# Interaction tower on one core: the last three steps in six units of 128 rows, dense sums ahead of the z copy, layers of the unit before between transposes and first contraction

## The chip, the cores and the metric

The kernel runs on one core of a Trainium2 chip. The metric is the device time of one execution in microseconds (us). The engines work side by side, each from its own list of instructions, and wait for each other through semaphores: TensorE (PE; its weight loads are shown apart as PEld), VectorE (DVE), ScalarE (ACT), GpSimd (POOL) and SyncE (SP), which here only issues DMA transfers. TensorE writes to PSUM, eight banks of 128 x 512 float32; the other memory is SBUF.

## What is computed

For each of 2048 rows, 16 embedding rows of 16 numbers are gathered from 16 tables, an interaction with 39 fields `r_x0` is formed, and three dense layers follow (shortened from the reference):

```python
e = jnp.stack([tbl_0[ids[:, 0]], ..., tbl_15[ids[:, 15]]], axis=1)      # 2048 x 16 x 16
A = jnp.repeat(r_x0, 16, axis=1)                                         # 39 fields, each 16 times
Bm = jnp.repeat(e, 39, axis=2).reshape(b, 16 * 39, 16)
z = jnp.einsum('bnh,bnd,nk,khd,kd->bkh', A, Bm, alpha, w, hv[..., 0]).reshape(b, 256)
h = jnp.concatenate([z, dense_ctx], axis=1)                              # 256 + 16
h = jnp.maximum(h @ W_top1 + b_top1, 0.0)                                # 272 -> 512
h = jnp.maximum(h @ W_top2 + b_top2, 0.0)                                # 512 -> 256
y = h @ W_top3                                                           # 256 -> 1
```

## The kernel before

The 2048 rows are worked through in 8 steps of 256 (`STEPS`, `W`); the last step is split into two halves of 128 rows. `UNITS` (L93) lists the resulting 9 units as (step, offset, width): units 0 to 6 are steps 0 to 6, units 7 and 8 the halves of step 7; `LAST` is 8.

Before unit 0 there is a set-up of some 62 us: six small tables are looked up with one-hot matrices, the weights `c_all` of the contraction are built from alpha, w and hv, and `dense_ctx` with its rows of the first weight matrix is split into bf16 parts (`dense_parts`, ready at the semaphore `dense_ready`).

GpSimd (L309 to L326) issues 160 indirect DMAs, one for each of ten large tables and each group of 128 rows, in the order of the rows; a group of 128 rows has 10 gathers, a step 20. Up to step 6 a step's gathers count on one semaphore (`gathered[s]`); step 7's first half counts on `gathered[7]`, its second half on three semaphores for three groups of tables (`gathered_last`, 4, 5 and 1 tables).

For each unit u, TensorE runs these helpers; what follows on ScalarE and VectorE is named with them:

- `transpose_e` (L546): waits for the gathers and transposes the gathered rows into a PSUM bank of the scratch ring; ScalarE copies them to `e_t` (L387, L388). The last unit does it in three parts (`transpose_last`, L556), one for each group of tables.
- `spread_e(u, c)` (L563), c = 0, 1, 2: spreads the embedding columns over the partitions with selection matrices into the banks `e_rep`.
- VectorE then forms five products of x and spread embeddings for each unit (L483 to L497; two from c = 0, two from c = 1, one from c = 2) into four buffers `piece`. In the first units it also transposes x for a later step (`transpose_x`, L430).
- `contract(k, u)` (L585), k = 0 to 4: multiplies product k with `c_all` and adds it up in the bank `zp`. After the fifth, ScalarE copies the sum to `z` (`copy_z`, L376).
- `first_layer(g, u)` (L600), g = 0, 1: half of the 512 outputs each. For each 128 outputs, two bf16 matrix products with `dense_parts` (L608, L609: the dense sums), then four instructions with z (L611). ScalarE adds the bias and cuts at zero (L394, L395) into `h1`.
- `second_layer` (L614), 16 instructions, then L398, L399 on ScalarE; `third_layer` (L625), 4 instructions, then ScalarE's copy of y (L405) and the transfer out (L407).

A matrix product in float32 shows as two instructions in the trace, so a first layer of one unit has 16 with z (and 8 in bf16), a second layer 16, a contraction of one product 16.

The order on TensorE is written out by hand (L651 to L692): the layers of unit u - 1 are woven into unit u. In units 1 to 3 and 7 the order is transposes, first_layer(0), three spreads, first_layer(1), contractions 0 and 1, second layer, contractions 2 and 3, third layer, contraction 4. In units 4, 5 and 6 (`FIRST_LAYER_FIRST`) both halves of the first layer stand ahead of the transposes. Four PSUM banks (`sc`) serve transposes and layers in turn: `USES` (L120) is the order of use, the n-th use takes bank n modulo 4, and `fill` (L505) waits until the use four before has been emptied. ScalarE empties them in the same order (L417 to L421).

SyncE (L238 to L306) loads x, stores it transposed to DRAM, and loads it back spread over the partitions (`load_x`, three loads of 1 MB of SBUF writes a step, two buffers). The loads for step s wait for the products of step s - 2 (L301).

Of the kernel before, what the change touches and what calls it, by code (L numbers as in the profile page):

```python
# [11 lines left out]
P = 128  # L12
B = 2048
# [79 lines left out]
UNITS = [(s, 0, W) for s in range(STEPS - 1)] + [(STEPS - 1, 0, P), (STEPS - 1, P, P)]  # L93
LAST = len(UNITS) - 1

# [7 lines left out]
FIRST_LAYER_FIRST = (4, 5, 6)  # L103


def uses_of(u):
    layers = [(name, u - 1) for name in ("a0", "a1", "b")] if u > 0 else []
    y = [("y", u - 1)] if u > 0 else []
    if u < LAST:
        if u in FIRST_LAYER_FIRST:  # L110
            return layers[:2] + [("eT", u)] + layers[2:] + y
        return [("eT", u)] + layers + y
    if u == LAST:
        a0, a1, b = layers
        return [("e0", u), a0, ("e1", u), a1, b, ("e2", u)] + y
    return layers + y

USES = [use for u in range(LAST + 2) for use in uses_of(u)]  # L120


def interaction_tower(nc, T, out):
    with ExitStack() as ctx:
# [84 lines left out]
        gathered = [sem(f"gathered{s}") for s in range(STEPS)]  # L209
# [28 lines left out]
        def _(sp):  # L238
# [58 lines left out]
            for s in range(2, STEPS):  # L297

                sp.wait_ge(x_t_out[s % 2], 16 * X_GROUPS * (s // 2 + 1))
                for c in range(3):  # L300
                    sp.wait_ge(prod_ready, NPIECE * (s - 2) + min(2 * (c + 1), NPIECE))  # L301
                    load_x(c, s)
# [6 lines left out]
        def _(pool):  # L309
# [7 lines left out]
            for g in range(last):  # L317
                if g == 0:
                    pool.wait_ge(ids_in[0], 16)
                if g == SUB:  # L320
                    pool.wait_ge(ids_in[1], 16)
                for t in GATHERED:
                    gather(g, t, gathered[g // SUB])
# [5 lines left out]
        def _(act):  # L329
# [87 lines left out]
            for u in range(LAST + 2):  # L417
                if u > 0:
                    copy_z(u - 1)
                for name, of in uses_of(u):  # L420
                    empty(name, of)  # L421
# [82 lines left out]
        def _(pe):  # L504
# [41 lines left out]
            def transpose_e(u):  # L546
                s, at, wd = UNITS[u]
                pe.wait_ge(gathered[s], 16 * len(GATHERED) * (wd // P))
                dst, full = fill("eT", u)
                for w in range(2):  # L550
                    for j in range(wd // P):
                        ins = nc.tensor.transpose(dst[0:E_ROWS[w], w * W + j * P:w * W + (j + 1) * P],  # L552
                                                  e_nat[:, SUB * s + j, E_COL0[w]:E_COL0[w] + E_ROWS[w]], ident)
# [46 lines left out]
            def first_layer(g, u):  # L600
                s, at, wd = UNITS[u]
                dst, full = fill(f"a{g}", u)
                pe.wait_ge(z_ready, u + 1)
                b = slice(s * W + at, s * W + at + wd)
                for mm in range(2):
                    part, cols = slice(mm * W, mm * W + wd), slice((2 * g + mm) * P, (2 * g + mm + 1) * P)
                    w_at = B + (2 * g + mm) * P
                    nc.tensor.matmul(dst[:, part], dense_parts[:, w_at:w_at + P], dense_parts[:, b], start=True, stop=False)  # L608
                    nc.tensor.matmul(dst[:, part], dense_parts[LOW, N1 + w_at:N1 + w_at + P], dense_parts[LOW, b], start=False, stop=False)  # L609
                    for a in range(2):  # L610
                        ins = nc.tensor.matmul(dst[:, part], w1[:, a, cols], z[:, a, 0:wd], start=False, stop=a == 1)  # L611
                ins.then_inc(full, 1)
# [38 lines left out]
            for u in range(LAST):  # L651
                if u == 1:
                    pe.wait_ge(mlp_in, 32)
                    pe.wait_ge(dense_ready, 3)
                if u in FIRST_LAYER_FIRST:
                    first_layer(0, u - 1)
                    first_layer(1, u - 1)
                transpose_e(u)
                if u > 0 and u not in FIRST_LAYER_FIRST:
                    first_layer(0, u - 1)  # L660
                for c in range(3):
                    spread_e(u, c)
                if u > 0 and u not in FIRST_LAYER_FIRST:
                    first_layer(1, u - 1)
# [119 lines left out]
```

## Time and profile before

| | us |
|---|---|
| time, median of 3 runs | 245.18 (243.57 to 246.38) |
| the profiled execution | 245.71 |
| its span, first to last instruction | 243.8 |
| TensorE busy (1658 matrix products) | 198.5 |
| GpSimd busy (160 gathers) | 158.5 |
| VectorE busy | 151.0 |
| ScalarE busy | 54.7 |
| mean granted clock of TensorE, of full speed | 0.979 |

All times within the profiled execution count from the span's start. Matrix products are pipelined and their ends are modelled, so distances between starts say more than the sum of durations. An engine's idle time is put down to what released it; "issue" means that the profile shows no releaser.

### The profile page before, as it was taken

What the parts mean: (1) busy time and instruction counts of PE and PEld (TensorE: products, weight loads), DVE (VectorE), ACT (ScalarE), POOL (GpSimd) and SP (SyncE); (2) the same over time, 40 slices, a digit from 0 to 9 for tenths busy, and PEclk for the clock granted to TensorE, in tenths of its full rate; (3) what the DMA queues carried; (4) which work ended last, traced back from release to release, by engine and by line L of the source; (5) the groups of instructions that cost most, each with busy time, mean ns of one, the idle gap of its engine ahead of it and who ended that gap; (6) DMA issues with size and microseconds to landing.
All of it is one profiled execution on the core that took longest, in us unless ns stands there. A gap on an engine that the chain in (4) does not pass through costs nothing.

```text
span 243.8 us, 4004 instructions
## 1 busy us (share of the span) xinstructions
PE 198.5 (81%) x1658; PEld 127.7 (52%) x1658; DVE 151.0 (62%) x148; ACT 54.7 (22%) x125; POOL 158.7 (65%) x164
## 2 busy tenths in 40 slices
PE   0039899997668999996699886988698679999985
PEld 0017365863423675673377454646365454775754
DVE  3459999999599595595059507931970394440720
ACT  2300372371201113112111230113012203123222
POOL 3787777878777777777777777777777777400000
PEclk9999999999988999999599999999999999999999
DMA  5999999794911989999898399269988000000000
GB/s 156 248 332 391 296 408 300 155 339 156 269 46 37 242 281 336 206 350 265 182 417 163 59 264 285 46 123 334 209 313 199 7 9 6 8 0 3 0 3 0
DMA packets 36483, 45.34 MB, mean 186 GB/s; under 512 B 26633, under 2 KB 29938, under 8 KB 33138
## 3 DMA queue, kind: packets, MB, share of 16 engines
q1 hardware_dynamic: 31328, 43.76, 58.9%
q0 software_dynamic: 5120, 1.32, 5.3%
q8 instruction: 13, 0.21, 0.4%
q14 instruction: 4, 0.03, 0.0%
q10 hardware_dynamic: 18, 0.01, 0.0%
HBM read 39.80 MB, written 5.28 MB: 185 GB/s over the span
## 4 chain that ended last, share of the span: by engine, by line
POOL 55%; issue 24%; PE 15%; DVE 3%; ACT 1%; DMA 1%; SPq 0%; ACTq 0%
POOL e_nat L312 55%; PE bank L621 4%; PE bank L611 4%; PE bank L595 3%; DVE prod L496 3%; PE bank L582 1%; PE bank L630 1%; PE bank L609 1%; DMA ids<-in_ids_dram 1%; ACT z L379 1%; PE bank L608 1%; ACT y L405 0%; SPq L259 0%; ACT h L399 0%; ACT h L394 0%
## 5 line engine op out<-in xcount | busy, mean ns | idle before, releaser
L312 POOL DMA_INDIRECT e_nat<-in_tbl_dram,ids x160 | 158.5, 991 | 51.3 <-issue 48.5
L496 DVE TENSOR_TENSOR prod<-x_odd,bank 128x2048 f32<-128x2048 f32 (+1 forms) x25 | 44.9, 1855 | 41.9 <-issue 32.7
L496 DVE TENSOR_TENSOR prod<-x_even,bank 128x2048 f32<-128x2048 f32 x20 | 44.3, 2282 | 30.6 <-issue 28.0
L595 PE MATMUL bank<-prod,c_all 128*32 128x256 f32 (+1 forms) x720 | 45.8, 368 | 10.2 <-DVE prod L496 10.2
L523 PE MATMUL bank<-late,small_parts 125*64 125x512 bf16 x216 | 36.2, 402 | 17.9 <-DVE late L473 17.5
L611 PE MATMUL bank<-z,late 128*128 128x256 f32 (+1 forms) x144 | 38.8, 394 | 0.0
L473 DVE TENSOR_SCALAR late<-x_odd,const 125x2048 bf16<-125x2048 f16 x54 | 36.3, 744 | 2.6 <-DMA x_odd<-idx 2.6
L523 PEld LDWEIGHTS bank<-late,small_parts 125*64 125x64 bf16 x216 | 20.5, 114 | 32.3 <-issue 17.7
L595 PEld LDWEIGHTS bank<-prod,c_all 128*32 128x32 f32 x720 | 21.6, 110 | 29.0 <-DVE prod L496 13.2
L621 PE MATMUL bank<-h,late 128*128 128x256 f32 (+1 forms) x144 | 30.3, 362 | 0.3 <-ACT h L395 0.3
L621 PEld LDWEIGHTS bank<-h,late 128*128 128x128 f32 x144 | 24.5, 190 | 5.9 <-issue 2.9
L611 PEld LDWEIGHTS bank<-z,late 128*128 128x128 f32 x144 | 24.1, 196 | 5.8 <-issue 0.4
L582 PE MATMUL bank<-e_t,sel_e 80*128 80x256 f32 (+4 forms) x72 | 19.9, 366 | 2.7 <-ACT e_t L387 2.7
L394 ACT ACTIVATE h<-bank,vectors 128x256 f32<-128x256 f32 (+1 forms) x18 | 8.1, 451 | 51.6 <-PE bank L611 51.6
L398 ACT ACTIVATE h<-bank,vectors 128x256 f32<-128x256 f32 (+1 forms) x9 | 4.1, 452 | 54.5 <-PE bank L621 54.5
L582 PEld LDWEIGHTS bank<-e_t,sel_e 112*128 112x128 f32 (+2 forms) x72 | 11.1, 190 | 5.1 <-issue 2.9
L582 PE MATMUL bank<-oh_t,sel_o 128*128 128x256 bf16 (+1 forms) x63 | 13.5, 261 | 0.0
L608 PE MATMUL bank<-dense_parts 128*128 128x256 bf16 (+1 forms) x36 | 9.7, 268 | 4.6 <-ACT z L379 4.6
L438 DVE STREAM_TRANSPOSE x_t<-x_nat 128x512 f32<-128x512 f32 x16 | 11.0, 685 | 2.2 <-DMA x_nat<-in_r_x_dram 2.2
L552 PE MATMUL bank<-const,e_nat 128*80 128x128 f32 (+1 forms) x30 | 5.2, 298 | 6.9 <-DMA e_nat<-in_tbl_dram,ids 4.7
L609 PE MATMUL bank<-dense_parts 32*128 32x256 bf16 (+1 forms) x36 | 9.8, 272 | 0.0
L340 ACT ACTIVATE oh_t<-bank 128x512 bf16<-128x512 f32 x12 | 6.2, 602 | 15.8 <-PE bank L523 15.8
(46 smaller groups left out, 109.3 us busy)
## 6 DMA issues: line engine op xcount, KB each, us to landing
x_even<-x_by_f SPq DMA_DIRECT2D x12, 1024.0 KB, 10.6
x_odd<-x_by_f SPq DMA_DIRECT2D x12, 1024.0 KB, 10.4
x_by_f<-x_t SPq DMA_DIRECT2D x32, 160.0 KB, 4.9
x_nat<-in_r_x_dram SPq DMA_DIRECT2D x8, 624.0 KB, 5.5
x_odd<-idx SPq DMA_DIRECT2D x6, 512.0 KB, 7.1
e_nat<-in_tbl_dram,ids POOLq DMA_INDIRECT x160, 4.7
prod<-n_dense_and_weights_dram SPq DMA_DIRECT2D x1, 1536.0 KB, 8.7
prod<-in_sel_a_dram SPq DMA_DIRECT2D x1, 1280.0 KB, 11.2
```

Of the source, the lines that this page charges most:

```text
L312: nc.gpsimd.indirect_dma_start(e_nat[:, g, n * D:(n + 1) * D], None, T[f"tbl_{t}"], bass.IndirectOffsetOnAxis(ap=ids[:, g, t:t + 1], axis= ...
L394: nc.scalar.activation(h1[:, m, 0:wd], src[:, 0:wd], ACT.Relu, bias=b1[:, m:m + 1])
L438: nc.vector.transpose(x_t[u][:, 0:16, :, j], x_nat[u][:, j, 0:4 * P].rearrange("p (c r a) -> p c a r", c=2, a=2)).then_inc(x_turned[u], 1)
L473: nc.vector.tensor_scalar(onehot[n % NOH][0:VP, :], idx[DENSE.index(t)][0:VP, :], vocab_row[0:VP, row:row + 1], None, ALU.is_equal).then_i ...
L496: nc.vector.tensor_tensor(piece[n % NPR][:, 0:HALF_H * wd].rearrange("p (h n) -> p h n", n=wd), x, e, ALU.mult).then_inc(prod_ready, 1)
L523: ins = nc.tensor.matmul(bank[g][64 * side:64 * side + 64, :], parts, onehot[n % NOH][0:VP, g * 512:(g + 1) * 512], start=c == 0, stop=c = ...
L582: ins = nc.tensor.matmul(e_rep[c][:, l * W:l * W + wd], sel, e, start=n == 0, stop=n == len(terms) - 1)
L595: ins = nc.tensor.matmul(zp[32 * q:32 * q + 32, half * W:half * W + wd], c_all[:, k, pair, :], piece[n % NPR][:, pair * wd:(pair + 1) * wd ...
L608: nc.tensor.matmul(dst[:, part], dense_parts[:, w_at:w_at + P], dense_parts[:, b], start=True, stop=False)
L609: nc.tensor.matmul(dst[:, part], dense_parts[LOW, N1 + w_at:N1 + w_at + P], dense_parts[LOW, b], start=False, stop=False)
L611: ins = nc.tensor.matmul(dst[:, part], w1[:, a, cols], z[:, a, 0:wd], start=False, stop=a == 1)
L621: ins = nc.tensor.matmul(dst[:, m * W:m * W + wd], w2[:, c, m * P:(m + 1) * P], h1[:, c, 0:wd], start=c == 0, stop=c == N1 // P - 1)
```

## The change

`UNITS` becomes 11 units: steps 0 to 4 whole, and steps 5, 6 and 7 in halves of 128 rows (units 5 to 10, `LAST` is 10). The gathers keep their order; each unit now has its own semaphore. `transpose_e` takes the offset of the half into account, and SyncE's wait for the products of step s - 2 takes the last unit of that step.

The first layer is cut in two: `dense_layer(g, u)` issues the two bf16 products for each 128 outputs, and stands in unit u itself, for g = 0 after contraction 2 and for g = 1 after contraction 4; it takes the scratch bank. `first_layer(g, u)` now only adds the products with z to that bank, and stands in the next unit.

The order in each unit is now: first_layer(0) of the unit before, transposes, first_layer(1), spreads 0 and 1, second layer, spread 2, contraction 0, third layer, contractions 1 and 2, dense_layer(0), contractions 3 and 4, dense_layer(1). In the last unit transpose_last(0) and (1) stand ahead of the first layer of the unit before. `FIRST_LAYER_FIRST` is gone. ScalarE's order, `emptied_in`, is now apart from the order in which banks are filled, `uses_of`. The waits for `mlp_in` and `dense_ready` move from the loop into the helpers.

```diff
@@ -90,8 +90,10 @@
 ALPHA_AFTER, C_AFTER = LAST_OF_PAIR[0], LAST_OF_PAIR[1]
 
 
-UNITS = [(s, 0, W) for s in range(STEPS - 1)] + [(STEPS - 1, 0, P), (STEPS - 1, P, P)]
+WHOLE = 5
+UNITS = [(s, 0, W) for s in range(WHOLE)] + [(s, at, P) for s in range(WHOLE, STEPS) for at in (0, P)]
 LAST = len(UNITS) - 1
+LAST_UNIT_OF = [max(u for u, unit in enumerate(UNITS) if unit[0] == s) for s in range(STEPS)]
 
 LAST_GATHERS = [[2, 3, 6, 13], [7, 8, 10, 11, 12], [14]]
 LAST_ROWS = [4 * D, E_ROWS[1], E_ROWS[0]]
@@ -100,24 +102,29 @@
 
 
 
-FIRST_LAYER_FIRST = (4, 5, 6)
-
 
 def uses_of(u):
-    layers = [(name, u - 1) for name in ("a0", "a1", "b")] if u > 0 else []
-    y = [("y", u - 1)] if u > 0 else []
+    layers = [("b", u - 1), ("y", u - 1)] if u > 0 else []
     if u < LAST:
-        if u in FIRST_LAYER_FIRST:
-            return layers[:2] + [("eT", u)] + layers[2:] + y
-        return [("eT", u)] + layers + y
+        return [("eT", u)] + layers + [("a0", u), ("a1", u)]
     if u == LAST:
-        a0, a1, b = layers
-        return [("e0", u), a0, ("e1", u), a1, b, ("e2", u)] + y
-    return layers + y
-
+        return [("e0", u), ("e1", u)] + layers + [("e2", u), ("a0", u), ("a1", u)]
+    return layers
 
 
 USES = [use for u in range(LAST + 2) for use in uses_of(u)]
+
+
+
+def emptied_in(u):
+    if u == 0:
+        return [("eT", u)]
+    a0, a1, b, y = [(name, u - 1) for name in ("a0", "a1", "b", "y")]
+    if u < LAST:
+        return [a0, ("eT", u), a1, b, y]
+    if u == LAST:
+        return [("e0", u), ("e1", u), a0, a1, b, y, ("e2", u)]
+    return [a0, a1, b, y]
 
 
 def interaction_tower(nc, T, out):
@@ -206,7 +213,7 @@
         x_turned = [sem(f"x_turned{u}") for u in range(2)]
         x_t_out = [sem(f"x_t_out{u}") for u in range(2)]
         x_in = [[sem(f"x{c}_in{u}") for u in range(2)] for c in range(3)]
-        gathered = [sem(f"gathered{s}") for s in range(STEPS)]
+        gathered = [sem(f"gathered{u}") for u in range(LAST)]
         gathered_last = [sem(f"gathered_last{c}") for c in range(3)]
         dense_in, dense_cast, dense_left, dense_ready = sem("dense_in"), sem("dense_cast"), sem("dense_left"), sem("dense_ready")
         small_hi, small_left, small_mid, small_lo = (sem(n) for n in ("small_hi", "small_left", "small_mid", "small_lo"))
@@ -298,7 +305,7 @@
 
                 sp.wait_ge(x_t_out[s % 2], 16 * X_GROUPS * (s // 2 + 1))
                 for c in range(3):
-                    sp.wait_ge(prod_ready, NPIECE * (s - 2) + min(2 * (c + 1), NPIECE))
+                    sp.wait_ge(prod_ready, NPIECE * LAST_UNIT_OF[s - 2] + min(2 * (c + 1), NPIECE))
                     load_x(c, s)
                 if s + 2 < STEPS:
                     store_x_t(s + 2)
@@ -314,13 +321,12 @@
                     bass.IndirectOffsetOnAxis(ap=ids[:, g, t:t + 1], axis=0)).then_inc(landed, 16)
 
             last = STEPS * SUB - 1
-            for g in range(last):
-                if g == 0:
-                    pool.wait_ge(ids_in[0], 16)
-                if g == SUB:
-                    pool.wait_ge(ids_in[1], 16)
-                for t in GATHERED:
-                    gather(g, t, gathered[g // SUB])
+            for u, (s, at, wd) in enumerate(UNITS[:LAST]):
+                if s < 2 and at == 0:
+                    pool.wait_ge(ids_in[s], 16)
+                for j in range(wd // P):
+                    for t in GATHERED:
+                        gather(SUB * s + at // P + j, t, gathered[u])
             for c, tables in enumerate(LAST_GATHERS):
                 for t in tables:
                     gather(last, t, gathered_last[c])
@@ -417,7 +423,7 @@
             for u in range(LAST + 2):
                 if u > 0:
                     copy_z(u - 1)
-                for name, of in uses_of(u):
+                for name, of in emptied_in(u):
                     empty(name, of)
             for v in range(2):
                 act.wait_ge(y_out[v], 16 * ((LAST + 2 - v) // 2))
@@ -545,12 +551,12 @@
 
             def transpose_e(u):
                 s, at, wd = UNITS[u]
-                pe.wait_ge(gathered[s], 16 * len(GATHERED) * (wd // P))
+                pe.wait_ge(gathered[u], 16 * len(GATHERED) * (wd // P))
                 dst, full = fill("eT", u)
                 for w in range(2):
                     for j in range(wd // P):
                         ins = nc.tensor.transpose(dst[0:E_ROWS[w], w * W + j * P:w * W + (j + 1) * P],
-                                                  e_nat[:, SUB * s + j, E_COL0[w]:E_COL0[w] + E_ROWS[w]], ident)
+                                                  e_nat[:, SUB * s + at // P + j, E_COL0[w]:E_COL0[w] + E_ROWS[w]], ident)
                 ins.then_inc(full, 1)
 
             def transpose_last(c):
@@ -597,19 +603,31 @@
                                                start=k == 0 and half == 0, stop=k == NPIECE - 1 and half == 1)
                 ins.then_inc(contracted, 1)
 
-            def first_layer(g, u):
+            def dense_layer(g, u):
+
                 s, at, wd = UNITS[u]
                 dst, full = fill(f"a{g}", u)
-                pe.wait_ge(z_ready, u + 1)
+                if u == 0:
+                    pe.wait_ge(dense_ready, 3)
                 b = slice(s * W + at, s * W + at + wd)
                 for mm in range(2):
-                    part, cols = slice(mm * W, mm * W + wd), slice((2 * g + mm) * P, (2 * g + mm + 1) * P)
-                    w_at = B + (2 * g + mm) * P
-                    nc.tensor.matmul(dst[:, part], dense_parts[:, w_at:w_at + P], dense_parts[:, b], start=True, stop=False)
+                    part, w_at = slice(mm * W, mm * W + wd), B + (2 * g + mm) * P
+
+                    nc.tensor.matmul(dst[:, part], dense_parts[:, w_at:w_at + P], dense_parts[:, b], start=mm == 0, stop=False)
                     nc.tensor.matmul(dst[:, part], dense_parts[LOW, N1 + w_at:N1 + w_at + P], dense_parts[LOW, b], start=False, stop=False)
+
+            def first_layer(g, u):
+                wd = UNITS[u][2]
+                k, before = scratch(f"a{g}", u)
+                pe.wait_ge(z_ready, u + 1)
+                if u == 0:
+                    pe.wait_ge(mlp_in, 32)
+                for mm in range(2):
+                    cols = slice((2 * g + mm) * P, (2 * g + mm + 1) * P)
                     for a in range(2):
-                        ins = nc.tensor.matmul(dst[:, part], w1[:, a, cols], z[:, a, 0:wd], start=False, stop=a == 1)
-                ins.then_inc(full, 1)
+                        ins = nc.tensor.matmul(sc[k][:, mm * W:mm * W + wd], w1[:, a, cols], z[:, a, 0:wd],
+                                               start=False, stop=mm == 1 and a == 1)
+                ins.then_inc(sc_full[k], 1)
 
             def second_layer(u):
                 wd = UNITS[u][2]
@@ -648,44 +666,46 @@
             pe.wait_ge(oh_kept, 4 * NPAIR)
 
             pe.wait_ge(c_ready, 4)
-            for u in range(LAST):
-                if u == 1:
-                    pe.wait_ge(mlp_in, 32)
-                    pe.wait_ge(dense_ready, 3)
-                if u in FIRST_LAYER_FIRST:
+            def unit(u):
+                if u > 0:
                     first_layer(0, u - 1)
+                transpose_e(u)
+                if u > 0:
                     first_layer(1, u - 1)
-                transpose_e(u)
-                if u > 0 and u not in FIRST_LAYER_FIRST:
-                    first_layer(0, u - 1)
-                for c in range(3):
-                    spread_e(u, c)
-                if u > 0 and u not in FIRST_LAYER_FIRST:
-                    first_layer(1, u - 1)
-                contract(0, u)
-                contract(1, u)
+                spread_e(u, 0)
+                spread_e(u, 1)
                 if u > 0:
                     second_layer(u - 1)
-                contract(2, u)
-                contract(3, u)
+                spread_e(u, 2)
+                contract(0, u)
                 if u > 0:
                     third_layer(u - 1)
+                contract(1, u)
+                contract(2, u)
+                dense_layer(0, u)
+                contract(3, u)
                 contract(4, u)
+                dense_layer(1, u)
+
+            for u in range(LAST):
+                unit(u)
             transpose_last(0)
+            transpose_last(1)
             first_layer(0, LAST - 1)
+            first_layer(1, LAST - 1)
             spread_e(LAST, 0)
-            transpose_last(1)
-            first_layer(1, LAST - 1)
+            second_layer(LAST - 1)
             spread_e(LAST, 1)
             contract(0, LAST)
-            second_layer(LAST - 1)
+            third_layer(LAST - 1)
             contract(1, LAST)
             transpose_last(2)
             contract(2, LAST)
             spread_e(LAST, 2)
-            third_layer(LAST - 1)
+            dense_layer(0, LAST)
             contract(3, LAST)
             contract(4, LAST)
+            dense_layer(1, LAST)
             first_layer(0, LAST)
             first_layer(1, LAST)
             second_layer(LAST)
```

## Rows read from the trace of the kernel before

**Rows 1.** The page: busy time, share of the span and instructions of each engine.

```profile
PE 198.5 (81%) x1658; PEld 127.7 (52%) x1658; DVE 151.0 (62%) x148; ACT 54.7 (22%) x125; POOL 158.7 (65%) x164
```

**Rows 2.** Table of stretches: length, busy time of each engine, granted clock, DMA share, GB/s.

```profile
117.70:123.00 5.30, 5.25 (x15) 3.30 (x16) 0.00 (x0) 0.65 (x2) 3.95 (x5) 0.50 0.76 204
...
166.90:190.20 23.30, 18.84 (x146) 11.69 (x144) 11.08 (x5) 4.84 (x12) 17.82 (x19) 1.00 0.85 243
...
221.20:234.10 12.90, 11.90 (x145) 8.69 (x144) 5.93 (x5) 3.28 (x12) 0.00 (x0) 1.00 0.01 3
```

**Rows 3.** Timeline of unit 4: start, us, engine, line, operation, tiles, count, [idle before].

```profile
144.65 0.60 PE L552 MATMUL bank<-const,e_nat 128*80 128x128 f32 x4
...
146.10 0.67 PE L582 MATMUL bank<-e_t,sel_e 80*128 80x256 f32 x2 [0.85 <-ACT e_t L387]
...
147.74 11.08 DVE L496 TENSOR_TENSOR prod<-x_even,bank 128x2048 f32<-128x2048 f32 x5 [10.14 <-issue]
...
161.40 0.27 PE L608 MATMUL bank<-dense_parts 128*128 128x256 bf16 x1 [0.83 <-ACT z L379]
...
166.92 0.60 PE L552 MATMUL bank<-const,e_nat 128*80 128x128 f32 x4
```

**Rows 4.** Timeline: two waits for gathers, and two gathers on GpSimd.

```profile
117.75 1.07 PE L552 MATMUL bank<-const,e_nat 128*80 128x128 f32 x4 [3.86 <-DMA e_nat<-in_tbl_dram,ids]
...
184.36 0.95 POOL L312 DMA_INDIRECT e_nat<-in_tbl_dram,ids  x1 [0.30 <-issue]
...
190.22 0.63 PE L552 MATMUL bank<-const,e_nat 128*80 128x128 f32 x4 [0.88 <-DMA e_nat<-in_tbl_dram,ids]
...
209.34 0.94 POOL L312 DMA_INDIRECT e_nat<-in_tbl_dram,ids  x1 [0.30 <-issue]
```

**Rows 5.** DMA issues: tiles, queue, count, KB, us to landing (first: 132 to 136 us).

```profile
e_nat<-in_tbl_dram,ids POOLq DMA_INDIRECT x4, 2.3
...
x_odd<-x_by_f SPq DMA_DIRECT2D x12, 1024.0 KB, 10.4
```

**Rows 6.** Timeline: first layer of unit 0, products of unit 2.

```profile
77.58 0.28 PE L608 MATMUL bank<-dense_parts 128*128 128x256 bf16 x1 [0.15 <-ACT z L379]
...
100.51 11.08 DVE L496 TENSOR_TENSOR prod<-x_even,bank 128x2048 f32<-128x2048 f32 x5 [5.91 <-issue]
```

**Rows 7.** Timeline: work on 128 rows, and a second layer on 256 and on 128.

```profile
209.47 0.39 PE L582 MATMUL bank<-e_t,sel_e 80*128 80x128 f32 x2
...
210.46 5.74 DVE L496 TENSOR_TENSOR prod<-x_odd,bank 128x1024 f32<-128x1024 f32 x5 [6.32 <-issue]
...
211.21 0.27 PE L608 MATMUL bank<-dense_parts 128*128 128x256 bf16 x1
...
214.06 1.08 PE L595 MATMUL bank<-prod,c_all 128*32 128x128 f32 x32
...
215.07 3.72 PE L621 MATMUL bank<-h,late 128*128 128x256 f32 x16
...
222.91 0.22 PE L608 MATMUL bank<-dense_parts 128*128 128x128 bf16 x1
...
223.22 0.71 PE L611 MATMUL bank<-z,late 128*128 128x128 f32 x4
...
228.13 2.05 PE L621 MATMUL bank<-h,late 128*128 128x128 f32 x16
```

**Rows 8.** Timeline of the last unit: transposes, products, z copy.

```profile
221.20 0.30 PE L561 MATMUL bank<-const,e_nat 128*64 128x128 f32 x1
...
225.29 4.79 DVE L496 TENSOR_TENSOR prod<-x_odd,bank 128x1024 f32<-128x1024 f32 x4 [9.09 <-PE bank L582]
...
230.69 0.31 PE L561 MATMUL bank<-const,e_nat 128*80 128x128 f32 x1
...
232.14 1.22 DVE L496 TENSOR_TENSOR prod<-x_odd,bank 128x1024 f32<-128x1024 f32 x1 [2.07 <-issue]
...
234.13 0.38 ACT L379 ACTIVATE z<-bank 128x256 f32<-128x256 f32 x1 [1.25 <-PE bank L595]
```

## Prediction

> **What bounds the kernel now.** I read the page's busy shares first. No engine is full: TensorE 81%, GpSimd 65%, VectorE 62% [rows 1]. An average over unlike stages says little, so the next view is the table of stretches. Inside one whole unit late in the run (166.9 to 190.2) TensorE computes for 18.8 us out of 23.3, VectorE for 11.1, at a granted clock of 1.00 [rows 2]: nothing is saturated there, so that stretch is set by a chain that passes from engine to engine. The timeline shows the chain. In unit 4 the transposes start at 144.65, the first spread at 146.10 (after 0.85 of waiting for the e_t copy), the five products at 147.74 for 11.08. The first layer can start only at 161.40, after the last contraction and the z copy, and runs to 166.92, where the transposes of unit 5 start [rows 3]. That is 22.3 us a unit: 3.1 + 11.1 + 2.6 + 5.5. While the first layer runs VectorE has nothing, and while the products run TensorE mostly waits.
>
> The second limit is the gathers. GpSimd issues them back to back: number 140 starts at 184.36, number 160 at 209.34 [rows 4], so one every 1.25 us, 12.5 for 128 rows, 25 for a step. Counting back, number 80 starts at 109.4, 100 at 134.4, 110 at 146.9, 120 at 159.4, 150 at 196.8, 159 at 208.1. Twice TensorE waits for them: until 117.75 for number 80 (8.3 us after its issue, after 3.86 of idling) and until 190.22 for number 140 (5.9 after) [rows 4]. In quiet stretches landing takes 2.3 us [rows 5]. So step 6 begins at 190.2 with two steps of work left, against a last gather that has landed by about 212. The run ends 32 us after that. The backlog is what can be removed.
>
> **The change, part by part.** *Early units (whole).* Unit 0's z is ready at 77.58 as before [rows 6]: dense_layer(1, 0) fills the time of its copy. From there the new order is first_layer(0), transposes, first_layer(1), spread, products. I price the 16 matrix products of a whole first layer without its dense sums by the 16 of a whole second layer, 3.7 us, so 1.85 a half [rows 7]. Transposes take 0.65, spread to first product 1.6 (146.10 to 147.74), products 11.08 [rows 3], and from the last product to the next first layer 1.9; the bounds of that are 1.3 (the last unit: product ends at 233.36, the z copy at 234.13 plus 0.38 plus 0.15 [rows 8]) and 2.6 (unit 4, where the third layer stood in between [rows 3]). I lean to the last unit, since third_layer now comes after contraction 0. The chain is then 1.85 + 0.65 + 1.85 + 1.6 + 11.1 + 1.9 = 18.9 a unit. Products of unit 1 start at 77.6 + 5.9 = 83.5, of unit 2 at 102.4 (before 100.51 [rows 6]), and the transposes of unit 3 could start at 102.4 + 11.1 + 1.9 + 1.85 = 117.3. That is 1.9 us lost, covered by the gather that lands at 117.75; uncovered, it would cost just that.
>
> *Units 3 and 4.* From 117.75, products start 4.1 later (0.65 + 1.85 + 1.6), at 121.9 (before 124.92: the half first layer with dense sums is gone from in front of them, and so probably is the long idle time that preceded it). Unit 4's transposes are then free at 121.9 + 11.1 + 1.9 + 1.85 = 136.7. Gather 100 lands between 134.4 + 2.3 = 136.7 and 134.4 + 8.3 = 142.7; x stores now fall beside it, but no x load does until unit 3's products are through, so I take 138. Products at 142.1, unit 5's transposes at 142.1 + 14.85 = 156.9 (before 166.92). Gather 110 has landed by 146.9 + 8.3 = 155.2 at the latest.
>
> *Half units.* TensorE's work in one, from rows of the same width: first layer 2.05 (as the 16 products of a half second layer), second 2.05, third 0.5 (4 of 16), transposes 0.4 (2 of 16 and their drain), spread 1.74 (209.47 to 211.21), five contractions 2.5 (two take 214.06 to 215.07), dense sums 4 x 0.31 = 1.24 (222.91 to 223.22) [rows 7]. Sum 10.5. The chain through VectorE: 1.03 + 0.4 + 1.03 + 1.0 (209.47 to 210.46) + 5.74 + 1.3 [rows 7, 8] = 10.5. Both limits meet, so I add 0.3 of friction: 10.8. Unit 5 carries unit 4's whole layers: 0.4 + 1.85 + 1.74 + 3.7 + 0.9 + 2.5 + 1.24 + 1.03 = 13.4. Transposes: unit 6 at 170.3, unit 7 at 181.1, unit 8 at 191.9, unit 9 at 202.7, transpose_last(0) at 213.5 (before 221.20 [rows 8]). Against these stand the gathers 120, 130, 140 and 150, landed at 161.7 to 167.7, 174.2 to 180.2, 190.2 (as observed) and 199.1 to 205.1 (the early end, since no load of x is left by then); of the last rows, numbers 159 and 160, at 210.4 and 211.6. So TensorE, not the gathers, is the bound, by a hair. A step costs 21.6 in halves against 18.9 whole: the split alone buys nothing; it pays because the chain it replaces took 22.3 and because the last step needs only half a step's work behind its last gathers.
>
> *What costs nothing, and its cover.* The dense sums (4 x 0.31 a half unit) move from behind z into the z copy and between contractions; they are in the 10.5. The banks of a0 and a1 are now held from one unit into the next, but with four banks each use takes the one freed four uses earlier: always emptied in the unit before. On ScalarE the e_t copy comes after a0's two activations; it still ends before first_layer(1) does. The wait for dense_ready moves into unit 0, where VectorE's third product waits for it already. The same 160 gathers are issued in the same order. SyncE's loads of x for step 7 now wait for unit 6's products: those end near 170.3 + 2.4 + 5.7 = 178.4, three loads of 10.4 each side by side [rows 5] land by 192 or so, needed at 205 (202.7 + 2.4). What is new: first_layer, second_layer and third_layer of the unit before now queue behind each transpose's gather wait, and in the last unit behind transpose_last(1). That wait has 3.1 us to spare (213.5 against 210.4).
>
> *Tail.* Before: transpose_last(0) at 221.20, first product at 225.29, the fifth at 232.14 after 2.07 of waiting for the late spread, z copy at 234.13, end 243.8 [rows 8]. After: to the first product 0.5 + 2.05 + 1.0 = 3.6. To the fifth 5.5 (4.9 if nothing waits, 6.85 as before; the second layer still stands before spread 1, but transpose_last(2), at 230.69 before [rows 8], comes sooner). Then 1.22, 0.77 to the z copy, and 9.67 - 1.24 = 8.4 to the end, without the dense sums. Sum 19.5, before 22.6.
>
> End 213.5 + 19.5 = 233.0, 10.8 below 243.8. The profiled execution took 245.71 (1.9 around its span), so 234.9; the median of the runs, 245.18, is 0.5 below it: 234.4, rounded to 234.5.
>
> **The clock.** After the idle time before 117.75 the granted clock read 0.50 (the 1.2 GHz level) from 117.7 to 123.0 [rows 2], and four transposes took 1.07 instead of 0.60 [rows 3, 4], a factor of 1.8. From 221.2 to 234.1, work of half width, it read 1.00 (2.4 GHz) [rows 2]. On that row I price the half units at the full clock. The Trainium skill's page "TensorE: Matmul & The Clock Gate", section "HAM oscillation — how this bites in real kernels", speaks against this change: short groups of matmuls on few columns, each ended by a wait for a DMA, fall back to the slow clock in every wait, and it advises against such loops. By that rule the last rival below would hold; the half-width stretch of this trace does not show it, but there the gathers had long landed.
>
> **Rivals.**
> - *Friction.* The half units have no slack, since TensorE's work and the chain are equally long; a few semaphore waits more and each takes the gathers' 12.5. Then four of them cost 4 x 1.7 = 6.8 more: 241. For it: the fine interleaving. Against it: in the half-width stretch of before TensorE was busy for 11.9 of 12.9 us [rows 2].
> - *No net gain.* Second layer and products don't overlap at half width because the activations sit between: 10.5 + 2.05 + some 1.5 of waits = 14 a half unit, 4 x 3.2 = 13 more: 247, within 1%.
> - *Slower, by the clock.* If TensorE catches up with the gathers, it waits before every transpose. Should the clock fall to 1.2 GHz each time and stay, a half unit takes 10.5 x 1.8 = 18.7, 7.9 more than 10.8. Four and the tail: about 270. It decides from 1.7 such half units on (13.4 us). For it: 117.7 to 123.0. Against it: the sum leaves TensorE hardly any idle time.
> - *Faster than forecast.* transpose_last(1) can't come before 210.4; with 19.2 behind it the end is at 229.6 at the earliest, 231 as a median.
>
> **How the numbers follow.** Forecast, 231 to 238 (its own range: gather 100 landing up to 3 late, friction of 0.2 either way): 0.66. Friction, 238 to 242: 0.18. Faster than 231: 0.05. No net gain: 0.07. Slower by the clock: 0.04. The range 231 to 241 holds the forecast and most of the friction, 0.82. About 1% is what a measurement of this kernel can tell from no change: faster 0.66 + 0.18 + 0.05 = 0.89, same 0.07, slower 0.04.
>
> **What would show it.** Right: transposes of unit 5 near 157 and of unit 9 near 203, half units 10.5 to 11.3 apart, transpose_last(0) near 213, some 19.5 from there to the end, granted clock 1.00 from 160 on. Wrong: unit 4's transposes after 141, idle time of TensorE ahead of transposes 6 to 9, half units of 12 or more, products of the first half waiting for the spread by over 1 us, a clock of 0.50 in a half unit.

## The result, and the profile after

The changed kernel takes 230.58 us (median of 6 runs, 229.84 to 231.52), beside 245.32 of the kernel before: a ratio of 0.9399, interval 0.9354 to 0.9445, or 14.7 us less. The forecast was 234.5 in a range of 231 to 241. The direction, the cause and the order of size held; the gain was under-estimated by 4 us, and the time lies just below the range. All ratios are of the fast executions; seven of the ten of the first experiment below were slower ones, its trace (span 242.7, the fast ones 238 to 240) among them.

The profiled execution took 229.84, its span 228.0. The page's busy shares, as in [rows 1]:

```profile
PE 196.0 (86%) x1940; PEld 138.1 (61%) x1940; DVE 151.8 (67%) x158; ACT 58.0 (25%) x145; POOL 157.6 (69%) x164
```

TensorE has 282 more matrix products than before and yet 2.5 us less of busy time, in a span 15.8 us shorter. The table of stretches, from transposes to transposes (whole units 3 and 4, units 5 to 8; columns as in [rows 2]):

```profile
116.70:136.50 19.80, 18.05 (x147) 11.93 (x145) 12.68 (x9) 4.86 (x12) 14.93 (x17) 1.00 0.90 251
136.50:155.10 18.60, 17.89 (x146) 12.10 (x147) 12.68 (x9) 3.30 (x8) 14.03 (x16) 1.00 0.72 198
155.10:168.20 13.10, 12.93 (x144) 10.51 (x143) 5.83 (x5) 3.60 (x10) 9.86 (x11) 1.00 0.97 270
168.20:178.40 10.20, 10.20 (x145) 8.65 (x144) 5.74 (x5) 2.85 (x10) 7.66 (x9) 1.00 0.52 175
178.40:188.60 10.20, 10.20 (x145) 8.65 (x144) 5.74 (x5) 2.85 (x10) 7.76 (x9) 1.00 0.62 162
188.60:198.90 10.30, 10.30 (x145) 8.61 (x143) 5.74 (x5) 2.85 (x10) 7.86 (x9) 1.00 0.10 10
```

A whole unit, 23.3 in [rows 2], now takes 18.6; a half unit takes 10.2, with TensorE busy in all of it, at the full clock. A part of the gain is the clock: in the trace of before, the wait that ended at 117.75 was followed by 5.25 us of TensorE work at 0.50 [rows 2, 4], some 2.3 us of loss by the factor of 1.8 of the transposes (an estimate); unit 3 of the changed kernel neither waits nor slows.

Where the chain of [rows 3] had 5.5 us of first layer behind the z copy, one half unit of after shows this in the timeline:

```profile
178.41 0.38 PE L558 MATMUL bank<-const,e_nat 128*80 128x128 f32 x2
...
180.60 5.74 DVE L502 TENSOR_TENSOR prod<-x_even,bank 128x1024 f32<-128x1024 f32 x5 [4.45 <-issue]
...
181.01 2.00 PE L639 MATMUL bank<-h,late 128*128 128x128 f32 x16
182.85 0.39 PE L588 MATMUL bank<-e_t,const 80*128 80x128 f32 x2
...
185.22 0.23 PE L616 MATMUL bank<-dense_parts 128*128 128x128 bf16 x1
...
185.86 1.18 PE L601 MATMUL bank<-prod,c_all 128*32 128x128 f32 x32
186.97 0.23 PE L616 MATMUL bank<-dense_parts 128*128 128x128 bf16 x1
187.10 0.38 ACT L385 ACTIVATE z<-bank 128x256 f32<-128x256 f32 x1 [2.38 <-PE bank L601]
...
187.61 1.16 PE L628 MATMUL bank<-z,late 128*128 128x128 f32 x8
```

The second layer (181.01) runs under the products. These end at 186.34, the contractions at 186.97; dense_layer(1) runs under the z copy (187.10), and the first layer starts at 187.61 without a gap. In this execution TensorE waits for gathers before unit 4, before unit 9 (0.2, on its weight loads) and at transpose_last(1); for a product it waits 0.71 in each whole unit, and for the last one at the end (compare [rows 4, 8]):

```profile
136.50 0.63 PE L558 MATMUL bank<-const,e_nat 128*80 128x128 f32 x4 [1.04 <-DMA e_nat<-in_tbl_dram,ids]
...
198.97 0.17 PEld L558 LDWEIGHTS bank<-const,e_nat 128*80 128x80 f32 x2 [0.20 <-DMA e_nat<-in_tbl_dram,ids]
...
207.01 0.94 POOL L319 DMA_INDIRECT e_nat<-in_tbl_dram,ids  x1 [0.30 <-issue]
...
208.11 0.30 PE L567 MATMUL bank<-const,e_nat 128*64 128x128 f32 x1
208.25 0.94 POOL L319 DMA_INDIRECT e_nat<-in_tbl_dram,ids  x1 [0.30 <-issue]
...
209.36 0.29 PE L567 MATMUL bank<-const,e_nat 128*112 128x128 f32 x1 [0.95 <-issue]
...
212.80 4.81 DVE L502 TENSOR_TENSOR prod<-x_odd,bank 128x1024 f32<-128x1024 f32 x4 [5.96 <-issue]
...
217.97 1.22 DVE L502 TENSOR_TENSOR prod<-x_odd,bank 128x1024 f32<-128x1024 f32 x1 [0.36 <-issue]
```

"issue" at 209.36 I read as the landing of gather 159: it was issued at 207.01, 2.35 earlier, and the gathers issued from 195 on take 2.4 in the median.

### The profile page after: what moved, and what is told of

Same layout as the page of the kernel before. It is cut to its first block and busy times, and to the rows that moved or that the text cites. A ratio compares the mean times of both kernels' runs of the same rounds, so it can differ in the third digit from the quotient of the medians.

```text
span 228.0 us, 4605 instructions
## 1 busy us (share of the span) xinstructions
PE 196.0 (86%) x1940; PEld 138.1 (61%) x1940; DVE 151.8 (67%) x158; ACT 58.0 (25%) x145; POOL 157.6 (69%) x164
## 5 line engine op out<-in xcount | busy, mean ns | idle before, releaser
L502 DVE TENSOR_TENSOR prod<-x_odd,bank 128x1024 f32<-128x1024 f32 (+1 forms) x30 | 45.4, 1570 | 32.8 <-issue 26.1
L502 DVE TENSOR_TENSOR prod<-x_even,bank 128x2048 f32<-128x2048 f32 (+1 forms) x25 | 44.7, 1854 | 24.4 <-issue 21.9
L601 PE MATMUL bank<-prod,c_all 128*32 128x128 f32 (+1 forms) x880 | 47.3, 331 | 6.2 <-DVE prod L502 6.2
L601 PEld LDWEIGHTS bank<-prod,c_all 128*32 128x32 f32 x880 | 24.7, 110 | 20.4 <-DVE prod L502 10.9
L628 PE MATMUL bank<-z,late 128*128 128x128 f32 (+1 forms) x176 | 32.3, 328 | 0.0
L639 PE MATMUL bank<-h,late 128*128 128x128 f32 (+1 forms) x176 | 30.4, 325 | 0.1
L588 PE MATMUL bank<-e_t,sel_e 112*128 112x128 f32 (+4 forms) x88 | 21.2, 337 | 0.5 <-ACT e_t L393 0.5
L588 PE MATMUL bank<-oh_t,sel_o 128*128 128x128 bf16 (+1 forms) x77 | 15.2, 244 | 0.0
L400 ACT ACTIVATE h<-bank,vectors 128x128 f32<-128x128 f32 (+1 forms) x22 | 9.2, 416 | 23.6 <-PE bank L628 23.6
L404 ACT ACTIVATE h<-bank,vectors 128x128 f32<-128x128 f32 (+1 forms) x11 | 4.6, 416 | 39.0 <-PE bank L639 39.0
L616 PE MATMUL bank<-dense_parts 128*128 128x128 bf16 (+1 forms) x44 | 11.4, 259 | 0.0
L617 PE MATMUL bank<-dense_parts 32*128 32x128 bf16 (+1 forms) x44 | 11.2, 254 | 0.0
L346 ACT ACTIVATE oh_t<-bank 128x512 bf16<-128x512 f32 x12 | 6.2, 602 | 15.8 <-PE bank L529 15.8
```

Of the source, the lines that this page charges most:

```text
L400: nc.scalar.activation(h1[:, m, 0:wd], src[:, 0:wd], ACT.Relu, bias=b1[:, m:m + 1])
L502: nc.vector.tensor_tensor(piece[n % NPR][:, 0:HALF_H * wd].rearrange("p (h n) -> p h n", n=wd), x, e, ALU.mult).then_inc(prod_ready, 1)
L588: ins = nc.tensor.matmul(e_rep[c][:, l * W:l * W + wd], sel, e, start=n == 0, stop=n == len(terms) - 1)
L601: ins = nc.tensor.matmul(zp[32 * q:32 * q + 32, half * W:half * W + wd], c_all[:, k, pair, :], piece[n % NPR][:, pair * wd:(pair + 1) * wd ...
L628: ins = nc.tensor.matmul(sc[k][:, mm * W:mm * W + wd], w1[:, a, cols], z[:, a, 0:wd], start=False, stop=mm == 1 and a == 1)
L639: ins = nc.tensor.matmul(dst[:, m * W:m * W + wd], w2[:, c, m * P:(m + 1) * P], h1[:, c, 0:wd], start=c == 0, stop=c == N1 // P - 1)
```

## The experiments

Theory A, the prediction's: three things set the next unit's transposes, whichever is last: TensorE's own work, the chain through VectorE, and the gathers; in a half unit the first two are equally long. The rivals credit one part alone.

**One part undone at a time.** Only the order and the dense sums, steps 5 and 6 whole:

```diff
-WHOLE = 5
+WHOLE = 7
```

> The changed order and the early dense sums, but steps 5 and 6 whole (only step 7 in halves, as before). Theory A (each unit's chain and the landing of its gathers set the next unit's transposes): unit 5 waits for gather 120 (162 to 167), unit 6 for gather 140 (near 190), unit 7 follows 18.6 later, unit 8 13.1 after that, and some 19 from there: span near 241, time near 242.5. Rival B (the order and the dense sums alone bring the gain, the halves of steps 5 and 6 are beside the point): time 231 to 234.

Measured: ratio to before 0.9805 (0.9713 to 0.9898), some 240.5 us, 10 above the changed kernel. Its timeline shows where the time is:

```profile
166.08 1.07 PE L558 MATMUL bank<-const,e_nat 128*80 128x128 f32 x4 [9.60 <-DMA e_nat<-in_tbl_dram,ids]
...
191.48 1.02 PE L558 MATMUL bank<-const,e_nat 128*80 128x128 f32 x4 [4.21 <-DMA e_nat<-in_tbl_dram,ids]
```

TensorE is ready 9.6 us before all gathers of step 5 have landed. The two waits are 13.8 us together; less the 3.6 that steps 5 and 6 take longer in halves than whole (20.4 each for 18.6), that is near the 10 between the two kernels, an estimate that leaves out the slower clock behind the waits. Now the halves alone, put into the kernel before; first with its first layers ahead of the transposes in steps 4 to 6, then (`FIRST_LAYER_FIRST = ()`) without. The semaphores follow the units, as in the change:

```diff
-UNITS = [(s, 0, W) for s in range(STEPS - 1)] + [(STEPS - 1, 0, P), (STEPS - 1, P, P)]
+WHOLE = 5
+UNITS = [(s, 0, W) for s in range(WHOLE)] + [(s, at, P) for s in range(WHOLE, STEPS) for at in (0, P)]
...
-FIRST_LAYER_FIRST = (4, 5, 6)
+FIRST_LAYER_FIRST = (4, 5, 6, 7, 8)
...
```

> Steps 5 to 7 in halves, but the weaving of before: dense sums behind z, layers where they stood, the whole first layer ahead of the transposes in units 4 to 8 (steps 4 to 6, as before). Theory A: unit 5's transposes stay near 167, a half unit takes 12 to 12.5 (first layer with dense sums 3.3 in the chain), the tail some 22: time near 240. Rival C (the halves alone bring the gain, since they let work start with the first half of a step's gathers): 231 to 234.

Measured: 1.0296 (1.0138 to 1.0453), 252.4 us: slower than before, where the expectation said 240, faster than before. Half units are 13.2 apart while the first layer leads (transposes at 181.44, 194.62, 207.79), then 9.0 and 10.8, and unit 5, which carries unit 4's whole layers, takes 15.8 (165.66 to 181.44). The terms of theory A hold all the same: the five half units up to transpose_last(0) at 227.65 take 12.4 on average, and the tail 22.4. The expectation's own sum failed: 167 + 5 x 12.25 + 22 is a span of 250 and a time of 252; 240 is what four half units would give.

> As the run before, but with transposes ahead of the first layer in every unit (no unit has its whole first layer first). Theory A: transposes of unit 4 near 138, of unit 5 near 157, half units near 11 (z copy not covered, dense sums in TensorE's way), tail some 22: time 237 to 241. Rival C: 231 to 234.

Measured: 0.9754 (0.9606 to 0.9903), 238.9 us; transposes of units 4 and 5 at 136.92 and 155.04, half units 10.85 apart behind unit 5: theory A. Rival C falls: the halves without the new order give from 3% loss to 2.5% gain, depending on where the first layer stands. No run moves it in the kernel before without the halves, so their share of those 2.5% stays open.

The changed kernel with the dense sums back behind z (the order of the banks follows, and the last unit is changed in the same way):

```diff
                 if u == 0:
                     pe.wait_ge(mlp_in, 32)
+                dense_layer(g, u)
...
                 contract(2, u)
-                dense_layer(0, u)
                 contract(3, u)
                 contract(4, u)
-                dense_layer(1, u)
...
```

> The changed kernel, but the dense sums back in the first layer, behind the wait for z. Theory A (the chain through VectorE is as long as TensorE's work): the dense sums are in the chain again: whole units 18.6 + 1.65 = 20.2, half units 10.2 + 1.24 = 11.4, the tail 1.24 longer: time near 243. Rival D (TensorE's work alone sets the spacing of the units, so only the uncovered z copy counts, 0.7 a unit over some eight units): 235 to 237.

Measured: 0.9993 (0.9948 to 1.0037): the whole gain is gone. Whole units are 20.28 apart, half units 11.40:

```profile
143.58 0.60 PE L553 MATMUL bank<-const,e_nat 128*80 128x128 f32 x4
...
163.86 0.38 PE L553 MATMUL bank<-const,e_nat 128*80 128x128 f32 x2
...
177.76 0.38 PE L553 MATMUL bank<-const,e_nat 128*80 128x128 f32 x2
...
189.16 0.38 PE L553 MATMUL bank<-const,e_nat 128*80 128x128 f32 x2
```

That is 18.6 + 1.65 and 10.2 + 1.24, to 0.1. Rival D falls.

**Which limit holds in a half unit.** The dense sums left out of the half units, then products on half of their slices, then both:

```diff
-                for mm in range(2):
+                for mm in range(2 if wd == W else 0):
...
+                        hh = HALF_H if wd == W else HALF_H // 2
...
```

Of these three kernels, and of the one after them, there are two executions each.

> Leaves the dense sums out of the half units (the contribution of dense_ctx for rows 1280 to 2047). Theory A (the chain through VectorE is exactly as long as TensorE's work in a half unit): the spacing of half units stays at 10.1 to 10.3, TensorE gets idle time before the first layer and between contractions, time unchanged within 1 us. Theory P (TensorE's work is the bound, 10.2 of 10.2 busy in the trace): spacing 9.0, time 5 to 7 lower.

Measured: 232.3 us, spacing 10.19, as in the changed kernel. Most of TensorE's 1.24 turns into waiting, for the last product and for z:

```profile
178.55 0.38 PE L558 MATMUL bank<-const,e_nat 128*80 128x128 f32 x2
...
186.53 0.64 PE L601 MATMUL bank<-prod,c_all 128*32 128x128 f32 x16 [0.40 <-DVE prod L502]
...
187.77 1.13 PE L628 MATMUL bank<-z,late 128*128 128x128 f32 x8 [0.60 <-ACT z L385]
...
188.74 0.38 PE L558 MATMUL bank<-const,e_nat 128*80 128x128 f32 x2
```

Theory P falls: a TensorE that is busy in 10.20 of 10.20 us is not the only bound. The time was 1.7 above the changed kernel's, where no change was expected. Span against span (230.5 and 228.0), 1.0 of it is gather 159, which landed at 210.34 in this execution, not 209.36, and 1.5 is the way from there to the end, at a lower clock (last section).

> In the half units each of VectorE's products is formed for 4 of 8 slices only (the rest of the buffer is left over from before), so five take some 3.2 instead of 5.74. Theory A: TensorE's work takes over at once: spacing of half units 9.8 to 10.2, the tail some 1 shorter, time 1 to 3 lower. Theory V (VectorE's chain alone is the bound): spacing 7.7, time 10 or more lower.

Measured: 230.2 us, spacing 10.09:

```profile
169.37 0.38 PE L559 MATMUL bank<-const,e_nat 128*80 128x128 f32 x2
...
179.46 0.38 PE L559 MATMUL bank<-const,e_nat 128*80 128x128 f32 x2
```

Theory V falls too. The time is 0.3 below the changed kernel's, within the spread of its executions, and not 1 to 3; the trace has waits for gathers of 0.43 before unit 9 and 0.76 at transpose_last(1).

> Both of the above at once (dense sums left out of the half units, their products on 4 of 8 slices). Theory A: only now does the spacing fall, to 8.6 to 9.0, until the gathers' 12.5 per 128 rows takes over: units wait for gathers 130, 140, 150 and the last ones, transpose_last(1) near 209.4 as before; time 1 to 3 lower than the changed kernel. With either P or V alone true this run would have the same spacing as the better one of the two runs above.

Measured: 231.6 us (230.1 and 233.2; the trace is of the second). Only with both does the spacing fall, to 9.33 from unit 6 to unit 7, less far than the 8.6 to 9.0 expected:

```profile
171.10 0.38 PE L559 MATMUL bank<-const,e_nat 128*80 128x128 f32 x2
...
180.43 0.38 PE L559 MATMUL bank<-const,e_nat 128*80 128x128 f32 x2
```

Then TensorE waits 0.50 for gather 140 before unit 8 and 2.43 at transpose_last(1), which comes at 210.11. A time 1 to 3 lower, as expected, is not shown: in the trace the gathers hold the last unit where they did before, and the end comes 21.2 later (last section).

**The gathers.** One table not gathered, its columns left at zero, 144 gathers in place of 160:

```diff
+FETCHED = [t for t in GATHERED if t != 8]
...
-                    for t in GATHERED:
+                    for t in FETCHED:
...
```

> One of the ten large tables (table 8) isn't gathered, its columns are zero: 144 gathers instead of 160, the last one 20 us earlier. Theory A: only the two waits that the changed kernel's trace shows go (1.04 before unit 4's transposes, 0.95 before transpose_last(1)): time 2 lower, 228 to 229.5, spacing of half units 10.2. Theory G (the gathers still set the pace from unit 4 on): time lower by 5 or more.

Measured: 228.3 us, 2.3 below; in the traces 225.6 against 228.0. Transposes of unit 4 at 134.96, spacing of half units 10.19, no wait for gathers. Theory G falls: past unit 4 the gathers cost the changed kernel 1.1 us in its trace, and all its waits for them 2.2.

**The place of the layers, the number of halves, the last wait.** Four kernels side by side:

> The changed kernel itself, unaltered, as the measure for the three runs beside it: 229.5 to 231.5.

Measured: 230.88 us, 0.9458 (0.9403 to 0.9514). Its trace (span 228.9) has the same spacing of 10.19, but other waits for gathers: 0.25 before unit 3, 1.04 before unit 4, 0.65 before unit 9, 0.39 at transpose_last(1).

```diff
             transpose_last(0)
-            transpose_last(1)
             first_layer(0, LAST - 1)
             first_layer(1, LAST - 1)
+            transpose_last(1)
...
```

> In the last unit transpose_last(1), which waits for the second to last gather, stands behind the first layer of the unit before instead of ahead of it. Theory A: the wait of 0.95 in the changed kernel's trace is hidden by 1.8 of first layer, the products of the last unit start 0.9 earlier, time 0.7 to 1.0 below the changed kernel. Rival (the wait only moves behind the first layer): no difference, within 0.3.

Measured: 229.67 us (229.62 to 230.56), 0.9406 (0.9355 to 0.9456); in medians 1.2 below the changed kernel beside it (230.46 to 232.75). Five of its six runs lie below all six of that one, though the two intervals against the kernel before overlap. The wait is gone from its trace (transposes at 209.04 and 210.97, no idle time): from transpose_last(0) to the end it takes 18.8, not 19.4 as in the trace beside it. That is 0.6 of the 1.1 between the two traces; the other 0.5 lies ahead of it, where unit 9 waited less for its gathers. This is the fastest version of this study that leaves nothing out.

```diff
+                spread_e(u, 2)
+                contract(0, u)
+                contract(1, u)
                 if u > 0:
                     second_layer(u - 1)
-                spread_e(u, 2)
-                contract(0, u)
-                if u > 0:
-                    third_layer(u - 1)
-                contract(1, u)
                 contract(2, u)
                 dense_layer(0, u)
                 contract(3, u)
+                if u > 0:
+                    third_layer(u - 1)
...
```

> As the run with the later transpose, but second and third layer stand where the kernel before had them in every unit: behind contraction 1 and behind contraction 3. Theory A: TensorE waits for the first two products and then holds the later contractions back by the second layer: whole units 19.5 to 20, half units 10.7 to 11.2, time 6 to 9 above the changed kernel. Rival (TensorE's total is what counts, the place of the layers isn't): time at most 1 above.

Measured: 0.9883 (0.9844 to 0.9922), 242.2 us, 11.3 above the changed kernel and 12.5 above the run with the later transpose, on which it is built. Whole units are 20.17, half units 11.44 apart: in spacing the place of the layers is worth as much as that of the dense sums, more than I expected. The timeline of a half unit shows how:

```profile
179.37 5.74 DVE L502 TENSOR_TENSOR prod<-x_odd,bank 128x1024 f32<-128x1024 f32 x5 [7.91 <-issue]
...
180.73 0.65 PE L601 MATMUL bank<-prod,c_all 128*32 128x128 f32 x16 [0.46 <-DVE prod L502]
181.77 0.65 PE L601 MATMUL bank<-prod,c_all 128*32 128x128 f32 x16 [0.39 <-DVE prod L502]
182.34 2.05 PE L639 MATMUL bank<-h,late 128*128 128x128 f32 x16
184.33 0.64 PE L601 MATMUL bank<-prod,c_all 128*32 128x128 f32 x16
```

TensorE idles for the first two products, then the second layer keeps contraction 2 waiting until 184.33, and the last contraction ends 1.9 after the last product.

> Four whole steps, then eight half units. Theory A: unit 4 (half a step) costs 13.1, the next 10.2, together 23.3 for a step that takes 18.6 whole, less the waits for gathers that no longer happen (1.04 and 0.95): time 2 to 4 above the changed kernel. Rival C (halves bring the gain): equal or lower.

Measured: 231.77 us, 0.9484 (0.9425 to 0.9543): 0.9 above, against 2 to 4:

```profile
137.05 0.38 PE L558 MATMUL bank<-const,e_nat 128*80 128x128 f32 x2
...
160.39 0.38 PE L558 MATMUL bank<-const,e_nat 128*80 128x128 f32 x2
...
170.58 0.38 PE L558 MATMUL bank<-const,e_nat 128*80 128x128 f32 x2
```

The split step does take 23.3 (137.05 to 160.39), but the half unit behind it takes 10.2, not the 13.1 that it takes behind a whole unit. So the split costs 1.8, not 4.7, before any wait that it saves; the expectation had left that out. The sign is theory A's, but the difference is within the intervals and not shown.

## Why the prediction came out too high

The mechanism held: the chain, TensorE's work and the gathers set the units as worked out. What failed are sizes: the half unit (10.8 worked out, 10.19 measured), the last unit (10.8 and 9.14), and the floor under the range, which took one execution's gathers as fixed. By its steps, span against span (233.0 worked out, 228.0 measured):

- *Early units.* Products of unit 2 at 101.93 (102.4 worked out), a whole unit 18.55 (18.9). Right; the loss there, 1.4 for 1.9, stayed hidden, as said. The wait at 117.75 was gone: gather 80 was issued 1.1 earlier than in the trace of before and had landed.
- *Unit 4's transposes*, 136.50 for 138: 1.5 too late. Gather 100 took 3.2 us, near the early end of the 2.3 to 8.3 stated, and was issued 1.1 earlier than in the trace of before, for which no bound was stated.
- *Units 4 and 5*, 18.58 for 18.9 and 13.14 for 13.4: 0.6.
- *Half units*, the mis-sized term: 10.19 for 10.8. I had priced groups of matrix products by their rows' lengths, which run on past the start of the next group: 2.05 for a second layer that passes TensorE on after 1.84 (181.01 to 182.85), 2.05 for a first layer of 1.9. That is 0.3. The other 0.3 was friction, added because two limits met. The three experiments above say that they do meet, and that it costs nothing. Together 1.65 over three units.
- *Last unit*, a plain error: transpose_last(0) stands ahead of first_layer(0) of unit 9, but I put it a full 10.8 behind unit 9's transposes (9.14 measured), and counted that first layer again in the tail. With the spacing, 1.65.
- *Tail*, 19.9 for 19.5: the wait of 0.95 at transpose_last(1), which I had thought covered by 3.1 us. TensorE was earlier than forecast, so the gathers became last there. Without it 18.9.

So the range's lower end failed with its floor. "Not before 210.4, with 19.2 behind it" used a gather time of one execution as if it were fixed (209.36 in this one), and a tail with the same over-sized terms (18.64 measured from there). A part of that was luck: GpSimd issued its last gather at 208.25 in this execution, and at 208.91 to 209.68 in the twelve other traces with 160 gathers. In the second trace of the changed kernel transpose_last(1) came at 210.20, close to the floor, and 18.7 from there to the end; its span of 228.9 is still 0.7 below the floor's 229.6.

Of the rivals, "faster than forecast", given 0.05, is what came; friction and no net gain did not happen (the rival that the prediction's passage on the clock calls the last is the third, "slower, by the clock"). The clock stayed at 1.00 in every half unit, but its mechanism exists: two experiments show it (below). One reading was wrong without touching the sum: while the products of a whole unit run, TensorE does not mostly wait; in the trace of before it is busy for 9.15 us of the 11.08 of unit 4's (147.74 to 158.82). That the split alone buys nothing was right: a step takes 20.4 in halves against 18.6 whole, and in the order of before the split cost 3%. What I did not see is how much of the gain hangs on each part: each of three, taken away, gave back 10 to 14.6 of the 14.7 us.

## What to carry to other kernels

In the half units a chain through VectorE and TensorE's own work were equally long. Moving work into waits paid in full there, with no friction to be added, and taking work out of one side alone gained 0.0 or 0.1 us a unit, out of both 0.9. So look for the second limit before a full engine is called the bound. Price a group of matrix products from its start to the next group's start, not by its row's length. And give a floor that rests on a DMA's landing the spread that landings show between executions.

## What was not expected of the hardware

A wait of 0.95 (changed kernel, 209.36) left the granted clock at 1.00. One of 2.48 at the same place, in the run without dense sums in half units, did not:

```profile
210.34 0.43 PE L567 MATMUL bank<-const,e_nat 128*112 128x128 f32 x1 [2.48 <-issue]
```

```profile
210.00:212.00 2.00, 1.66 (x8) 1.69 (x9) 0.00 (x0) 0.28 (x1) 0.17 (x1) 0.52 0.07 12
212.00:214.00 2.00, 2.00 (x12) 1.88 (x11) 0.00 (x0) 0.68 (x3) 0.00 (x0) 0.63 0.00 0
214.00:216.00 2.00, 2.00 (x17) 1.65 (x18) 0.73 (x1) 0.57 (x2) 0.00 (x0) 1.00 0.00 0
```

The clock fell to the 1.2 GHz level in the table of stretches, and from that transpose to the end it took 20.2 us instead of 18.6. In the run with both left out, 2.43 of waiting was followed by 0.50 to 0.52 until 218, and 21.2 to the end:

```profile
212.00:214.00 2.00, 2.00 (x10) 1.43 (x8) 0.00 (x0) 0.67 (x3) 0.00 (x0) 0.50 0.00 0
```

With less work TensorE came to that gather at 207.6 and 207.4 in these two traces, at 208.1 and 209.5 in the two of the changed kernel, and it paid for the longer wait with its clock; the gather itself landed 1.0 and 0.7 later than in the first of those. The Trainium skill's page "TensorE: Matmul & The Clock Gate", section "HAM oscillation — how this bites in real kernels", says that waits for a DMA between groups of matmuls bring the slow clock back; these two runs agree, at waits of 2.4 to 2.5 us.

One long wait is not needed, though. In unit 0, of the kernel before as of the changed one, contractions of 1.07 that wait 0.8 to 1.1 each for a product were followed by 0.50 as well (lines of the kernel before):

```profile
69.20 1.07 PE L595 MATMUL bank<-prod,c_all 128*32 128x256 f32 x16 [1.13 <-DVE prod L496]
...
72.00:74.00 2.00, 1.41 (x16) 0.33 (x12) 2.00 (x2) 0.00 (x0) 1.70 (x2) 0.50 0.12 8
```

What these cases have in common, and the wait of 0.95 has not, no run here shows.
